# Reordering ScalarE's and TensorE's work in a depthwise-plus-GRN block, with one tap moved between engines for three units

## The diff under test

For units 3, 4 and 5 the product `("up", 3)` is no tap of ScalarE and GpSimd but one more of VectorE; the counts in all waits follow. ScalarE's square comes before its energy, and the first product of the next unit after the first GELU. TensorE does the fourth piece of the convolution before the second expansion. At the end one energy goes from VectorE to ScalarE, one finish comes before VectorE's last sum, one shrink comes before the last statistics and another after two expansions, and the last stores go over two queues.

```diff
+EARLY, EARLY_TAP = (3, 4, 5,), ("up", 3)
+def dve_taps(u):
+    return DVE_TAPS[:-1] + [EARLY_TAP] + DVE_TAPS[-1:] if u in EARLY else DVE_TAPS
+def act_taps(u):
+    return [t for t in ACT_TAPS[u % 2] if u not in EARLY or t != EARLY_TAP]
...
             for s in SLOTS_RUN:                       # ScalarE
                 w, e, n = s - 1, s - 2, s - 3
+                if w in range(UNITS):
+                    square(w)
                 if n in range(UNITS):
                     add_squares(n, 1)
-                if w in range(UNITS):
-                    square(w)
-                if s + 1 < UNITS:
-                    product(s + 1, 0)
                 if w in range(UNITS):
                     square_mean(w)
                     root(w)
...
-                for i, between in enumerate(((1, 2), (), (3, 4), ())):
+                for i, between in enumerate(((0, 1), (), (2, 3, 4), ())):
...
+            add_squares(LAST - 2, 1)
             square(LAST)
...
             root_energy(B - 1)
+            for u in range(LAST - 1, UNITS):
+                for c in range(2):
+                    store_chunk(act, u, c, 1)
...
-                take(N_DVE)                           # VectorE
-
-            finish(LAST - 4, 0)
-            add_squares(LAST - 2, 1)
+                if s == LAST:
+                    take(len(DVE_TAPS) - taken[0])
+                    finish(LAST - 4, 0)
+                take(len(DVE_TAPS) + 2)
+
             sum_energy(B - 2)
...
                 conv(2)                               # TensorE
+                conv(3)
                 at_e(0, 1)
-                conv(3)
...
             shrink(LAST - 4, 0)
+            shrink(LAST - 4, 1)
             statistics(LAST)
             expand(LAST - 1, 0, 0)
             expand(LAST - 1, 0, 1)
-            shrink(LAST - 4, 1)
             respond(B - 2)
             widen(0)
             widen(1)
             expand(LAST - 1, 1, 0)
             expand(LAST - 1, 1, 1)
-            shrink(LAST - 3, 0)
             expand(LAST, 0, 0)
             expand(LAST, 0, 1)
+            shrink(LAST - 3, 0)
```

More of the change, by code:

```diff
@@ L62, with taps_end, prods_end, parts_end @@
 ACT_TAPS = [MIDDLE + SIDES, MIDDLE[::-1] + SIDES]
+EARLY, EARLY_TAP = (3, 4, 5,), ("up", 3)
[3 more added lines that the diff above has]
+    return [t for t in ACT_TAPS[u % 2] if u not in EARLY or t != EARLY_TAP]
+def taps_end(u):
+    return sum(len(dve_taps(i)) + 1 for i in range(u + 1))
+def prods_end(u):
+    return sum(len(act_taps(i)) for i in range(u + 1))
+def parts_end(u):
+    return sum(len(act_taps(i)) - 1 for i in range(u + 1))
 def build(nc, x, k_td, k_dt, k_lr, k_rl, fc1, ln1_w, ln1_b, fc2, ln2_w, ln2_b,
@@ L555, in sem @@
             return ctx.enter_context(nc.semaphore(name))
-        N_DVE, N_ACT = len(DVE_TAPS) + 1, len(ACT_TAPS[0])
-        PART_STEPS = N_ACT - 1
+        PART_STEPS = len(ACT_TAPS[0]) - 1
         VAR_STEPS = 2
@@ L692, in resp_col, with store_chunk @@
             return stat_ps[:, 2 * STAT_COLS:2 * STAT_COLS + 1] if b < B - 1 else psum[:, 3, 0:1]
+        o = out.rearrange("b c (j p) w -> b p c j w", p=2)
+        def store_chunk(queue, u, c, p):
+            b, j = u // 2, ROWS * (u % 2) + CROWS * c
+            queue.wait_ge(finished, 2 * u + c + 1)
+            queue.dma_start(o[b, p][:, j:j + CROWS, :], x[C * p:C * p + C, b, j:j + CROWS, :]).then_inc(stored, 16)
         block = ctx.enter_context(nc.Block())
@@ L697, in _ @@
         def _(sp):
-            o = out.rearrange("b c (j p) w -> b p c j w", p=2)
             def cross(u):
@@ L702, in cross @@
                 if u >= 2:
-                    sp.wait_ge(tap_step, N_DVE * (u - 1))
+                    sp.wait_ge(tap_step, taps_end(u - 2))
                 lo, hi = max(ROWS * h - 1, 0), min(ROWS * (h + 1) + 1, HP)
@@ L714, in store @@
                     sp.dma_start(o[b, p][:, j:j + ROWS, :], x[C * p:C * p + C, b, j:j + ROWS, :]).then_inc(stored, 16)
[L716 to L720, removed]
             def spread_rstd(u):
@@ L748, in _ @@
                 for c in range(2):
-                    store_chunk(u, c)
+                    store_chunk(sp, u, c, 0)
             sp.wait_ge(stored, 32 * (UNITS + 2))
@@ L773, in add_product @@
             def add_product(u, n):
-                _, rows, cols, _ = place(u, *ACT_TAPS[u % 2][n])
-                pool.wait_ge(prod_ready, N_ACT * u + n + 1)
+                _, rows, cols, _ = place(u, *act_taps(u)[n])
+                pool.wait_ge(prod_ready, prods_end(u - 1) + n + 1)
                 if u + n > 1:
-                    pool.wait_ge(part_step, PART_STEPS * u + n - 1)
+                    pool.wait_ge(part_step, parts_end(u - 1) + n - 1)
                 add_part(u, rows, cols, prod[:, n - 1, rows, cols])
@@ L800, in make_spread @@
             def make_spread():
-                pool.wait_ge(tap_step, N_DVE * LAST)
+                pool.wait_ge(tap_step, taps_end(LAST - 1))
                 for k in range(SUBS):
@@ L811, in _ @@
                     norm(e)
-                for n in range(1, N_ACT):
+                for n in range(1, len(act_taps(s))):
                     add_product(s, n)
@@ L828, in product @@
             def product(u, n):
-                src, rows, cols, weight = place(u, *ACT_TAPS[u % 2][n])
+                src, rows, cols, weight = place(u, *act_taps(u)[n])
                 if n == 0:
                     if u > 1:
-                        act.wait_ge(tap_step, N_DVE * (u - 1))
+                        act.wait_ge(tap_step, taps_end(u - 2))
                     dst = part[:, u % 2, rows, cols]
@@ L835, in product @@
                     if u >= 1:
-                        act.wait_ge(part_step, PART_STEPS * (u - 1) + n)
+                        act.wait_ge(part_step, parts_end(u - 2) + min(n, len(act_taps(u - 1)) - 1))
                     dst = prod[:, n - 1, rows, cols]
@@ L840, in square @@
             def square(u):
-                act.wait_ge(tap_step, N_DVE * (u + 1))
+                act.wait_ge(tap_step, taps_end(u))
                 if u > 0:
@@ L913, in _ @@
                     for p in between:
-                        if s + 1 < UNITS:
+                        if s + 1 < UNITS and p < len(act_taps(s + 1)):
                             product(s + 1, p)
+            add_squares(LAST - 2, 1)
             square(LAST)
@@ L952, in add_part @@
             def add_part(u):
-                dve.wait_ge(part_step, PART_STEPS * (u + 1))
-                dve.wait_ge(tap_step, N_DVE * u + N_DVE - 1)
+                dve.wait_ge(part_step, parts_end(u))
+                dve.wait_ge(tap_step, taps_end(u) - 1)
                 if u >= INNERS:
@@ L960, in take_tap @@
             def take_tap(u, i):
-                if i == N_DVE - 1:
+                if i == len(dve_taps(u)):
                     return add_part(u) if u > 0 else add_first_part()
-                src, rows, cols, weight = place(u, *DVE_TAPS[i])
+                src, rows, cols, weight = place(u, *dve_taps(u)[i])
                 if i == 0:
@@ L967, in take_tap @@
                 else:
-                    dve.wait_ge(tap_step, N_DVE * u + i)
+                    dve.wait_ge(tap_step, taps_end(u - 1) + i)
                 if u == 0:
@@ L981, in second_chunk @@
                                        weight, None, ALU.mult))
-                for i in range(N_DVE - 2):
+                for i in range(len(DVE_TAPS) - 1):
                     src, rows, cols, weight = place(0, *DVE_TAPS[i])
@@ L989, in add_first_part @@
             def add_first_part():
-                dve.wait_ge(part_step, PART_STEPS)
+                dve.wait_ge(part_step, parts_end(0))
                 dve.wait_ge(conv_done, 2)
-                dve.wait_ge(tap_step, N_DVE - 1)
+                dve.wait_ge(tap_step, taps_end(0) - 1)
                 second = inner[:, 0, CROWS:ROWS, :]
@@ L1118, in take @@
                     if s in range(UNITS):
-                        for i in range(taken[0], min(taken[0] + n, N_DVE)):
+                        for i in range(taken[0], min(taken[0] + n, len(dve_taps(s)) + 1)):
                             take_tap(s, i)
@@ L1198, in convolve @@
                     if u >= 2:
-                        pe.wait_ge(tap_step, N_DVE * (u - 1))
+                        pe.wait_ge(tap_step, taps_end(u - 2))
                         pe.wait_ge(xlo_ready, u - 1)
@@ L1238, in widen @@
                     pe.wait_ge(spread_made, SUBS)
-                    pe.wait_ge(tap_step, N_DVE * UNITS)
+                    pe.wait_ge(tap_step, taps_end(LAST))
                 for g in range(2):
@@ L1253, in expand @@
                 if e == FREE_CONV + 1:
-                    pe.wait_ge(tap_step, N_DVE * LAST)
+                    pe.wait_ge(tap_step, taps_end(LAST - 1))
                 if 0 < e <= FREE_CONV:
```

## The program it belongs to

```python
pooled = x.mean((2, 3))
hdn = _ln(pooled @ w_fc1.T, ln1_w, ln1_b)
dyn_w = (hdn @ w_fc2.T).reshape(b * c, 1, 5, 5)      # a depthwise 5x5 kernel of each image
out = depthwise_conv(x, dyn_w)
out = layernorm over channels (ln2_w, ln2_b)
out = gelu(einsum('bchw,oc->bohw', out, w_expand))     # 64 -> 256 channels
gx = sqrt(sum(out**2, (2, 3)));  nx = gx / (mean over channels of gx + EPS)
out = gamma * (out * nx) + beta + out
out = einsum('bohw,co->bchw', out, w_shrink) + x
```

## Where the time went without the edit

| what | value |
|---|---|
| time, median of 3 | 838.02 us (837.55 to 840.32) |
| profiled execution: its own time, its span | 838.94 us, 837.0 us |
| granted TensorE clock, mean | 0.976 |
| busy share PE, PEld, DVE, ACT, POOL | 93%, 76%, 74%, 49%, 56% |
| second block, 620 to 638 us: busy of 18.0 us | PE 17.51, DVE 15.23, ACT 17.59, POOL 16.90 |
| second block, 638 to 656 us: busy of 18.0 us | PE 16.93, DVE 17.65, ACT 17.20, POOL 14.36 |

### Its profile

The page is one execution under the profiler, slowest core; times in us unless marked ns, Lnnn a source line. Parts: engine busy times, 40 slices in busy tenths (PEclk is TensorE's granted clock), DMA queues, the critical chain, the costliest instruction groups (busy, mean ns, idle before and its releaser), DMA issues. The chain is left out here.

```text
span 837.0 us, 15644 instructions
## 1 busy us (share of the span) xinstructions
PE 779.9 (93%) x5399; PEld 637.4 (76%) x5399; DVE 620.8 (74%) x1137; ACT 407.4 (49%) x497; POOL 467.8 (56%) x458
## 2 busy tenths in 40 slices
PE   5999999999999999999999988787899999999886
PEld 5999998999998999999999986544444444444332
DVE  4666666666665666667888878998799898989875
ACT  5591003777772000000000006379999999999871
POOL 2333333333333333336888884888889889898610
PEclk9999999999999999999999996989999999999999
DMA  6760000000000000000000002132233443433224
GB/s 145 158 176 0 0 0 1 1 0 0 0 0 2 0 0 0 0 0 2 0 0 0 0 0 50 44 83 57 53 79 82 93 106 85 103 78 82 60 69 102
DMA packets 61572, 35.81 MB, mean 43 GB/s; under 512 B 41504, under 2 KB 59488, under 8 KB 61536
## 3 DMA queue, kind: packets, MB, share of 16 engines
q1 hardware_dynamic: 61536, 35.36, 17.9%
HBM read 17.85 MB, written 9.37 MB: 33 GB/s over the span
## 5 line engine op out<-in xcount | busy, mean ns | idle before, releaser
L481 PE MATMUL psum<-line_hi,taps_hi 128*128 128x256 f32 x1270 | 202.9, 292 | 11.7 <-DVE taps_lo L377 8.4
L495 PE MATMUL psum<-line_lo,taps_hi 128*128 128x256 f32 x1270 | 202.5, 291 | 0.8 <-DVE line_lo L430 0.8
L489 PE MATMUL psum<-line_hi,taps_lo 128*128 128x256 f32 x1270 | 202.0, 291 | 0.0
L430 DVE SCALAR_TENSOR_TENSOR line_lo<-psum,rest 128x256 fp32r<-128x256 f32 x254 | 108.2, 426 | 123.7 <-POOL rest L262 115.4
L481 PEld LDWEIGHTS psum<-line_hi,taps_hi 128*128 128x128 f32 x1270 | 177.1, 192 | 12.8 <-issue 9.2
L495 PEld LDWEIGHTS psum<-line_lo,taps_hi 128*128 128x128 f32 x1270 | 176.4, 191 | 2.0 <-DVE line_lo L430 1.8
L262 POOL TENSOR_TENSOR rest<-x,line_hi 128x256 f32<-128x256 f32 x127 | 82.8, 652 | 168.3 <-DVE line_hi L421 168.3
L489 PEld LDWEIGHTS psum<-line_hi,taps_lo 128*128 128x128 f32 x1270 | 176.7, 191 | 0.0
L771 POOL TENSOR_TENSOR part<-part,prod 128x960 f32<-128x960 f32 (+2 forms) x64 | 145.2, 2269 | 18.5 <-ACT prod L838 11.3
L262 POOL TENSOR_TENSOR rest<-by_h,line_hi 128x256 f32<-128x256 f32 x127 | 91.5, 720 | 83.4 <-DVE line_hi L421 83.4
L314 ACT ACTIVATE by_h<-x (+1 forms) x128 | 85.7, 670 | 105.9 <-DVE x L410 104.2
(11 more groups left out here) (159 smaller groups left out, 761.6 us busy)
## 6 DMA issues: line engine op xcount, KB each, us to landing
stage<-in_x_dram SPq DMA_DIRECT2D x32, 256.0 KB, 4.1
rstd_wide<-rstd_dram SPq DMA_DIRECT2D x30, 256.0 KB, 5.4
out_dram<-x SPq DMA_DIRECT2D x28, 256.0 KB, 5.5
crossed<-x SPq DMA_DIRECT2D x16, 256.0 KB, 3.5
crossed<-x SPq DMA_DIRECT2D x16, 240.0 KB, 3.3
out_dram<-x SPq DMA_DIRECT2D x8, 128.0 KB, 2.5
rstd_dram<-rstd SPq DMA_DIRECT2D x15, 64.0 KB, 1.5
fc_in<-in_L_conv_w_fc_dram SPq DMA_DIRECT2D x2, 100.0 KB
```

The lines of the kernel that those rows point to most:

```text
L430: dve.scalar_tensor_tensor(out=line_lo[:, (slot + 1) % SLOTS, :, part], in0=as_lines(line_ps[slot][:, 0:LINE]), scalar=0.0, in1=as_lines(r ...
L481: mm = pe.matmul(line_ps[slot][:, 0:LINE], taps_hi[:, s, d, :], line_hi[:, slot, :, d:d + WP], start=(d == 0), stop=(d == OFFSETS - 1))
L489: pe.matmul(line_ps[slot][:, 0:LINE], taps_lo[:, s, d, :], line_hi[:, slot, :, d:d + WP], start=False, stop=False, skip_group_check=True)
L495: mm = pe.matmul(line_ps[slot][:, 0:LINE], taps_hi[:, s, d, :], line_lo[:, slot, :, d:d + WP], start=False, stop=(d == OFFSETS - 1), skip_ ...
```

## Expected

The prediction took a loop between ScalarE and TensorE to set the steady period. Gains of 2.2 + 3 + 1.0 + 0.6 = 6.8 us, less about 1 us for gaps elsewhere, gave 832.2 us, range 828.5 to 836.5 us.

## Measured

Change in run time: -0.29%.

| | before | changed |
|---|---|---|
| median, 9 runs each | 838.15 us (836.55 to 840.32) | 835.62 us (835.08 to 838.08) |
| ratio to before, 95% interval | | 0.9971 (0.9960 to 0.9982) |
| profiled execution: its own time, its span | 838.94 us, 837.0 us | 837.79 us, 836.1 us |

The changed kernel is 2.5 us faster, 0.29%; I had forecast 5.8 us. A second series of the same kernel, further down, gave 0.9957 (0.9940 to 0.9973).

The account below looks back on a forecast made before the run.

Parts of the forecast that it names:

- within 0.3%: Whole kernel: changed time within 0.3% of the time before, chance 0.12; faster by over 0.3% had 0.82, slower 0.06.
- the steady units: About 566 to 797 us: square before energy mostly removes ScalarE's waits of 0.29 and 0.40 us; 0.2 us each, 2.2 us.
- the early units: Units before the steady ones: square 2.1 us sooner, about 1.5 us left by TensorE's convolution; two to three units give 3 us.
- The end order: At the end: shrink fills TensorE's 3.47 us wait, variance no longer behind the energy, square 0.7 us later; 1.0 us gained.
- Two queues for the last stores: Last stores: two queues save the time to issue one more, 0.6 us.
- the tap moved to VectorE: Early units: the tap given to VectorE takes 1.05 us off ScalarE, which needs it.
- The way to the slower side: VectorE, 17.7 us busy every second unit, becomes last with three more 1.25 us taps; end's order costs 1 us: 841.5 us.
- The deduction of 1 us for gaps elsewhere: Whole kernel: about 1 us off the summed gain for gaps opening elsewhere, since four engines are over 85% busy.

## Afterwards

### Why the prediction was partly right

The median, 835.62 us, lies in the range of 828.5 to 836.5 us, and the direction was right, but the size was not: 2.5 us instead of the forecast 5.8 us. At 0.29% the change even falls in the case "within 0.3%", to which I had given a chance of 0.12. Two terms of the sum failed, 5.2 of its 6.8 us together: that of the steady units and that of the early units. The units gave nothing that the traces resolve, and that the median still lies inside the range is due to the range's width.

The main cause of the measured gain is the end, behind the last regular unit. With the new end alone, and the units as before, the kernel took 836.33 us against 839.03 us, ratio 0.9972 (0.9959 to 0.9984), where the whole change has 0.9971 (0.9960 to 0.9982). The traces put most of it between VectorE's reciprocals of units 14 and 15: 14.56 us before, 13.23 us after.

- **The end order, forecast 1.0 us: right in kind, 1.5 us in these traces.** From VectorE's reciprocal of unit 14 to the end of the last finish the traces show 42.0 us before and 40.5 us after. The reasons held: the wait of TensorE for the last square fell from 3.47 to 0.28 us with a shrink in it (and 2.44 us of waiting for VectorE's finish in front of the shrink), and VectorE's variance no longer stands behind an energy of 3.88 us, which had held it 1.33 us after the mean square was done. The square starts 0.5 us later, where I had said 0.7 us. What I had not seen is that the statistics behind the shrink take 1.08 us instead of 1.78 us, at a granted clock of 1.00 instead of 0.64; before, that time was hidden behind the energy. How much each of the two is worth alone wasn't measured. ScalarE's wait of 1.67 us fell to 0.31 us and VectorE waits 0.86 us for the later shrink, as forecast; that ScalarE would wait 1.82 us for its next pair of GELUs instead I hadn't seen. In a second trace of the changed kernel the end gained only 0.9 us with the stores: a shrink there took 3.49 us instead of 1.94 us, at a granted clock of 0.77 from 798 to 802 us.
- **Two queues for the last stores, forecast 0.6 us: right in kind, 0.4 us in size.** The span ends 4.97 us after the last finish instead of 5.38 us. The Trainium skill (DMA: Bandwidth & Descriptors, section "Issuing engines are not separate DMA queues") says that starting transfers from several engines saves only the time to start them, because they share the same DMA engines; the trace agrees, with 0.4 us saved of 5.4 us.
- **The steady units, forecast 0.2 us each, 2.2 us in all: this step failed, and gave nothing.** Two units take 36.0 us before and after. I had seen that TensorE's part of the loop stays, and counted the waits of 0.29 and 0.40 us as gain all the same. They weren't on one line that alone sets the period: the chains of the runs point to at least three lines that close at about 36.0 us. One goes from the second GELU over the third expansion, convolution, statistics, root and first GELU back; one over VectorE, from the response through its taps to the variance; one is ScalarE's own work, 34.8 us, with its short round trips. The change shortened VectorE's, by a response that comes 0.4 us sooner (I had said 1.4 us), and lengthened TensorE's, by the fourth convolution piece in front of the second expansion; the chain of waits moved from the one to the other. With that piece put back, the period was 36.06 us, with VectorE on the chain again. With one of the two products between the first GELUs moved in the kernel before, TensorE had slack (it waited 0.39 and 0.66 us for the square), and the period was 36.22 us. With all three shortened at once (one product there, the square first, the response directly behind the second expansion, the piece behind it) it fell, to 35.26 us, and the kernel took 829.91 us, ratio 0.9896 (0.9879 to 0.9912). Whether two of the three would have been enough isn't shown. ScalarE's work was nearly the same in all of these. The Trainium skill (Perfetto Trace Analysis, "Identifying the Most-Contended Engine" and "Optimization Strategy") says to take the engine with the highest occupancy and to find what ends its gaps; of the three engines it judges so, the trace has ScalarE first (34.79 of 36.00 us). But taking away one kind of gap there made another one longer, as the mean square's wait shows (0.29 to 0.45 us).
- **The early units, forecast 3 us, the largest term: this step failed too.** The square did come sooner in the order, but the last GELU in front of it now waits 1.29 us for TensorE instead of 0.52 us, and up to 2.5 us in another early unit, so the square's earlier place is used up. At unit 14 one trace of the changed kernel is 0.3 us behind the kernel before, the other 1.7 us ahead. Unit 14's reciprocal comes 285.09, 286.62 and 287.04 us after the block's start in the traces with the whole new order of the units (the second of these without the moved tap), 286.20 and 286.78 us in the two with the old one. The times don't resolve a gain either: the end alone gives as much as the whole change, within 1 us. The argument that the tap moved to VectorE frees ScalarE's path was wrong: with it left on ScalarE the kernel took 836.00 us, ratio 0.9964 (0.9946 to 0.9982), which leaves no room for the 2 to 3 us that the tap should have cost; ScalarE waits for TensorE there. In the traces TensorE's ten-matmul stretches in these units take up to 4.50 us instead of 2.6 us, in windows of 6 us whose granted clock was 0.50 to 0.79. All three traces with the fourth piece in front of the second expansion have two or three such slow stretches; of the five with it behind, four have none and one has one of 3.4 us, but slow stretches of five matmuls (1.97 to 2.43 us instead of 1.39 us). Putting the fourth piece back gave one such stretch at full speed (2.63 us) in its trace, but a time of 835.42 us, which isn't distinct from the changed kernel. So the order moves the slow stretches, and what it costs or gives in all is open.
- **The way to the slower side**, VectorE becoming the last by three more taps, didn't come: the kernel without them takes the same time within the noise. (The terms named for it, three taps of 1.25 us and 1 us at the end, would give 842.8 us; the 841.5 us left 1.3 us out without saying why.)

Two readings behind these terms were off as well. From 566 to 797 us there are thirteen units and not sixteen, by VectorE's reciprocals; and from unit 2 to unit 4 they are 19.5 us apart, not 18.0 to 18.6 us.

The deduction of 1 us for gaps elsewhere was the right thought with a number much too small: of the 5.2 us forecast for the units, some 4 to 5 us had to go, since the whole gain is 2.5 us and the end's share of it about 2 us.

### What to carry to other kernels

When four engines are busy for most of a repeating unit (here 87 to 97% of it), write down each closed line from a point of one unit to the same point of the next, over all engines, before pricing a wait; a wait is worth only its line's lead over the next one, and where lines are tied a reordering that helps one alone is worth nothing. Here the edits that helped one line and left or lengthened another kept the period at 36.0 to 36.2 us, and all three together took it to 35.26 us for two units. What lies behind the last unit was the easier gain here: the terms read from its rows came out within about half a microsecond.

### What the runs showed of the hardware

- The granted TensorE clock in the same stretch of the same kernel differed between executions: from 560 to 566 us it was 0.50 (the 1.2 GHz level) in the first trace of the changed kernel and 1.00 (2.4 GHz) in the second, though TensorE had been busy 3.81 of the 6 us before in both. Further back the two had already parted: the clock was 0.64 and 0.78 from 548 to 554 us, behind 1.63 and 2.29 us of work from 542 to 548 us. The stretch of ten matmuls there took 4.50 us in the first. Executions of one kernel were 3 us apart (835.08 to 838.08 us), as much as the change is worth, so one trace for each kernel doesn't settle differences of 2 us in these units.
- A single shrink at the end took 1.94 us in one execution and 3.49 us in another, after TensorE had been idle 2.44 us before it in both.
- The 32 small matmuls of the last statistics took 1.78 us at a granted clock of 0.64 behind an idle time of 3.47 us, and 1.08 us at 1.00 with a shrink of 1.94 us in between.
